# Position bias of the first attention stage: from a TensorE matmul to a VectorE add

**Trace summary.** The page is one execution under the profiler, slowest core; times in us unless marked ns, Lnnn a source line. Parts: engine busy times, 40 slices in busy tenths (PEclk is TensorE's granted clock), DMA queues, the critical chain, the costliest instruction groups (busy, mean ns, idle before and its releaser), DMA issues. The chain is left out here.

```text
span 2594.1 us, 53062 instructions
## 1 busy us (share of the span) xinstructions
PE 1983.5 (76%) x17102; PEld 1512.1 (58%) x17103; DVE 1652.4 (64%) x5862; ACT 1440.9 (56%) x3660; POOL 578.8 (22%) x670
## 2 busy tenths in 40 slices
PE   4898898768999987999999956776776765077730
PEld 3555565465676766888888844554544544066530
DVE  1444444444776764666666639999999996456652
ACT  1777777515998973555555526666666661234320
POOL 1000000011100101111111102222222223773656
PEclk7999999857999997999999976666666665589975
DMA  4000000060000000000000000000000001565532
GB/s 93 6 5 4 5 5 4 3 259 25 18 10 10 10 18 7 2 0 0 0 0 0 0 11 5 5 5 4 5 4 5 3 0 35 160 210 183 181 116 60
DMA packets 92362, 95.53 MB, mean 37 GB/s; under 512 B 24338, under 2 KB 68546, under 8 KB 90178
## 3 DMA queue, kind: packets, MB, share of 16 engines
q1 hardware_dynamic: 74818, 60.31, 7.6%
q0 software_dynamic: 8192, 16.79, 2.2%
q10 hardware_dynamic: 9216, 16.78, 1.7%
HBM read 49.79 MB, written 44.06 MB: 36 GB/s over the span
## 5 line engine op out<-in xcount | busy, mean ns | idle before, releaser
L950 DVE TENSOR_TENSOR f_hidden_low<-f_hidden,f_hidden_high 128x512 f16<-128x512 f32 x256 | 184.4, 725 | 109.3 <-ACT f_hidden_high L1067 108.5
L1297 ACT ACTIVATE s_ex<-s_bank,s_nmx 128x128 f32<-128x128 f32 x512 | 145.9, 368 | 160.9 <-DVE s_nmx L1252 160.9
L1523 POOL TENSOR_TENSOR c_sc<-c_over,c_ex 128x512 f32<-128x512 bf16 x128 | 148.7, 1162 | 376.8 <-DVE c_over L1601 326.6
L1662 ACT ACTIVATE c_ex<-c_sc,c_nmx 128x128 f32<-128x128 f32 x512 | 163.6, 391 | 67.1 <-POOL c_sc L1523 42.9
L429 DVE TENSOR_REDUCE nmx<-bank 128x4 f32<-128x512 f32 x128 | 88.6, 692 | 155.0 <-PE bank L601 154.8
L1063 ACT ACTIVATE f_hidden<-f_up,f_b 128x512 f32<-128x512 f32 x256 | 174.8, 683 | 22.2 <-PE f_up L1020 22.0
L1191 POOL TENSOR_TENSOR s_rstd<-s_mom,s_neghalf 128x1 f32<-128x1 f32 x128 | 70.2, 548 | 490.6 <-DVE s_mom L179 490.6
L498 ACT ACTIVATE eh<-bank,nmx 128x128 f32<-128x128 f32 x512 | 147.2, 381 | 55.3 <-DVE nmx L429 55.3
L1032 PE MATMUL f_down<-f_w_high,f_hidden_high 128*128 128x128 f16 x1024 | 174.8, 219 | 1.5 <-DVE f_hidden_low L950 1.5
L1032 PE MATMUL f_down<-f_w_high,f_hidden_low 128*128 128x128 f16 x1024 | 174.8, 219 | 0.0
L1032 PE MATMUL f_down<-f_w_low,f_hidden_high 128*128 128x128 f16 x1024 | 174.8, 219 | 0.0
(11 more groups left out here) (375 smaller groups left out, 5701.5 us busy)
## 6 DMA issues: line engine op xcount, KB each, us to landing
slots_in<-r_zeros SPq DMA_DIRECT2D x16, 1024.0 KB
e_xg<-slots_in SPq DMA_DIRECT2D x64, 256.0 KB
slots_out<-e_yo ACTq DMA_DIRECT2D x64, 256.0 KB
f_w<-in_L_ffn_W SPq DMA_DIRECT2D x16, 256.0 KB, 3.0
e_staged<-in_L_ffn_keys SPq DMA_DIRECT2D x16, 256.0 KB, 3.6
e_staged<-in_L_ffn_values SPq DMA_DIRECT2D x16, 256.0 KB, 3.7
xres<-in_x SPq DMA_DIRECT2D x4, 512.0 KB, 6.3
cx<-in_ctx SPq DMA_DIRECT2D x32, 64.0 KB, 1.8
```

The costliest lines, as they stand in the source:

```text
L950: eng.tensor_tensor(hidden_parts[1][:, n % RING, c, :], hidden[:, n % RING, c, :], hidden_parts[0][:, n % RING, c, :], ALU.subtract).then_ ...
L1297: m = act.activation(ex[:, s, h * P:(h + 1) * P], bank[s][g % 2][:, h % HG * P:(h % HG + 1) * P], ACT.Exp, bias=nmx[:, s, h:h + 1])
L1523: pool.tensor_tensor(sc[:, s, g * 512:(g + 1) * 512].rearrange("p (h k) -> p h k", h=HG), over[:, s, :, :], ex[:, s, :].rearrange("p (h k) ...
L1662: m = act.activation(ex[:, s, h % HG * P:(h % HG + 1) * P], sc[:, s, h * P:(h + 1) * P], ACT.Exp, bias=nmx[:, s, h:h + 1])
```

**Timings so far.**

| what | value |
|---|---|
| device time, median of 3 | 2590.89 us |
| profiled execution | 2595.95 us, span 2594.1 us |
| TensorE matmul busy | 1983.5 us (76%) |
| TensorE weight load busy | 1512.1 us (58%) |
| VectorE busy | 1652.4 us (64%) |
| ScalarE busy | 1440.9 us (56%) |
| GpSimd busy | 578.8 us (22%) |

**Task.**

```python
# 32 sequences, 16 heads, 8 channels per head
q = (x @ w_q.T).reshape(B, S, N_HEADS, D_K)
k = (x @ w_k.T).reshape(B, S, N_HEADS, D_K)
v = (x @ w_v.T).reshape(B, S, N_HEADS, D_K)
scores = jnp.einsum('bqhd,bkhd->bhqk', q, k) / math.sqrt(D_K)
scores = scores + _position_bias(S, rel_bias_table)[None]
attn = jax.nn.softmax(scores, axis=-1)
out = jnp.einsum('bhqk,bkhd->bqhd', attn, v).reshape(B, S, D_MODEL)
return out @ w_o.T

# the decoder
x = x + _L0_attn_ref(_layernorm(x, axis=-1), ...)
x = x + _L0_xattn_ref(_layernorm(x, axis=-1), ctx_1024, ctx_1024, ...)
...
```

**Patch.** The bias is expanded once, ahead of the loop, into a float32 table in SBUF (`btab`, 128 x 2048), by the same two matmuls per group and a ScalarE copy. For every sequence and group, TensorE then writes only the scores to the bank; VectorE adds the table while moving them to SBUF (into `eh`), and takes the maxima from there; ScalarE takes the exponentials from `eh` in place. The bank is free for group `g + 2` once the add is done. The lists are drawn up with a `PERIOD` of 13.0 in place of 14.5 and with the new steps. Two pairs of semaphores (`qk` and `v`) become one with two counts.

```diff
-    PERIOD = 14.5
+    PERIOD = 13.0
...
+        btab = sb("btab", [P, H * P])
...
-                ("pe", ("scores", g), 0.7, [("act", "spread")] if g == 0 else [("act", "value")] if g == 1 else
-                 [("act", ("exps", g - 2))]),
-                ("dve", ("row_max", g), 0.65, [("pe", ("scores", g))]),
+                ("pe", ("scores", g), 0.3, [("act", "spread")] if g == 0 else [("act", "value")] if g == 1 else
+                 [("dve", ("biased", g - 2))]),
+                ("dve", ("biased", g), 0.7, [("pe", ("scores", g))]),
+                ("dve", ("row_max", g), 0.65, [("dve", ("biased", g))]),
                 ("act", ("exps", g), 1.1, [("dve", ("row_max", g))]))] +
             [task for g in range(NG) for task in (
                 ("pe", ("turn_weights", g), 0.5,
-                 [("act", ("exps", g)), ("act", ("exps", g + 2) if g < 2 else ("weights", g - 2))]),
+                 [("act", ("exps", g)), ("dve", ("biased", g + 2)) if g < 2 else ("act", ("weights", g - 2))]),
...
             dve.wait_ge(x_in, 64)
+            dve.wait_ge(table_ready, NG)
...
+            def biased(s, i, g):
+                dve.wait_ge(t.sh_ps.sem[s], t.sh_ps.at(i, g))
+                dve.tensor_tensor(eh[:, s, g * 512:(g + 1) * 512], bank[s][g % 2][:, :],
+                                  btab[:, g * 512:(g + 1) * 512], ALU.add).then_inc(t.biased.sem[s], 1)
+
             def row_max(s, i, g):
-                dve.wait_ge(t.sh_ps.sem[s], t.sh_ps.at(i, g))
+                dve.wait_ge(t.biased.sem[s], t.biased.at(i, g))
                 dve.tensor_reduce(nmx[:, s, g * HG:(g + 1) * HG],
-                                  bank[s][g % 2][:, :].rearrange("p (h k) -> p h k", h=HG),
+                                  eh[:, s, g * 512:(g + 1) * 512].rearrange("p (h k) -> p h k", h=HG),
                                   AX_X, ALU.max, negate=True).then_inc(t.nmx.sem[s], 1)
...
+            for g in range(NG):
+                act.wait_ge(table_ps, g + 1)
+                act.copy(btab[:, g * 512:(g + 1) * 512], bank[3][g % 2][:, :]).then_inc(table_ready, 1)
...
-                    m = act.activation(eh[:, s, h * P:(h + 1) * P], bank[s][g % 2][:, h % HG * P:(h % HG + 1) * P],
+                    m = act.activation(eh[:, s, h * P:(h + 1) * P], eh[:, s, h * P:(h + 1) * P],
                                        ACT.Exp, bias=nmx[:, s, h:h + 1])
...
             pe.wait_ge(bias_in, 32)
+            for g in range(NG):
+                if g >= 2:
+                    pe.wait_ge(table_ready, g - 1)
+                for part in range(2):
+                    m = pe.matmul(bank[3][g % 2][:, :], flip16[:, :], bias[:, part, g * 512:(g + 1) * 512],
+                                  start=part == 0, stop=part == 1)
+                m.then_inc(table_ps, 1)
+            pe.wait_ge(table_ready, NG)
...
             def scores(s, i, g):
...
                 if g >= 2:
-                    pe.wait_ge(t.eh.sem[s], t.eh.at(i, g - 2))
+                    pe.wait_ge(t.biased.sem[s], t.biased.at(i, g - 2))
                     pe.sem_inc(tgate, 1)
                 out = bank[s][g % 2]
-                for part in range(2):
-                    pe.matmul(out[:, :], flip16[:, :], bias[:, part, g * 512:(g + 1) * 512],
-                              start=part == 0, stop=False, skip_group_check=True)
                 r = slice(32 * g, 32 * g + 32)
                 for j in range(HG):
                     m = pe.matmul(out[:, j * P:(j + 1) * P], qs[r, s, j * P:(j + 1) * P],
-                                  ks[r, s, j * P:(j + 1) * P], start=False, stop=True,
-                                  skip_group_check=True, tile_position=(32 * g, 0))
+                                  ks[r, s, j * P:(j + 1) * P], start=True, stop=True, tile_position=(32 * g, 0))
...
             def turn_weights(s, i, g):
 
+                pe.wait_ge(t.eh.sem[s], t.eh.at(i, g))
+                pe.sem_inc(tgate, 1)
                 if g < 2:
-                    pe.wait_ge(t.eh.sem[s], t.eh.at(i, g + 2))
+                    pe.wait_ge(t.biased.sem[s], t.biased.at(i, g + 2))
```

More of the change, by code:

```diff
@@ L247, in layer0_attention @@
         rel_ps, rel_ready, fold_ps, fold_ready = sem("rel_ps"), sem("rel_ready"), sem("fold_ps"), sem("fold_ready")
+        table_ps, table_ready = sem("table_ps"), sem("table_ready")
         consts, consts_g, act_consts = sem("consts"), sem("consts_g"), sem("act_consts")
@@ L252, in layer0_attention @@
         t = stages(nc, "a0", SL, (
-            "var", "rstd", "xn", "xt_ps", "xt", "v_ps", "v", "low", "qk",
+            "var", "rstd", "xn", "xt_ps", "xt", "v_ps", "low",
             "o_ps", "o", "ot_ps", "ao", "aot_ps", "aot", "x1_ps", "x1",
-            "s_ps", "vo_ps", "e", "vo", "x2_ps", "colmax"), ("sh_ps", "nmx", "eh", "pt_ps", "pt"), ("qk_ps", "high", "spread_ps", "cg_ps", "cg"))
+            "s_ps", "vo_ps", "e", "vo", "x2_ps", "colmax"), ("sh_ps", "biased", "nmx", "eh", "pt_ps", "pt"), ("qk_ps", "high", "spread_ps", "qkv", "cg_ps", "cg"))
         def normed(n, before):
@@ L367, in _ @@
         def _(dve):
-            open_stages(dve, t.var, t.xn, t.low, t.nmx, t.colmax, t.ao, t.vo, t.x1)
+            open_stages(dve, t.var, t.xn, t.low, t.biased, t.nmx, t.colmax, t.ao, t.vo, t.x1)
             dve.wait_ge(w_in, 16 * 22)
@@ L465, in _ @@
             run(dve, order["dve"], TURNS, {
-                "norm": norm, "centre": centre, "low": low, "row_max": row_max,
+                "norm": norm, "centre": centre, "low": low, "biased": biased, "row_max": row_max,
                 "divide": divide, "add1": add1, "col_max": col_max, "scale_v": scale_v, "add2": add2}, steps, SL * 6)
@@ L470, in _ @@
         def _(act):
-            open_stages(act, t.xt, t.high, t.qk, t.v, t.eh, t.pt, t.o, t.aot, t.cg, t.e)
+            open_stages(act, t.xt, t.high, t.qkv, t.eh, t.pt, t.o, t.aot, t.cg, t.e)
             act.wait_ge(consts_g, 5)
             act.wait_ge(fold_ready, 6)
+            for g in range(NG):
+                act.wait_ge(table_ps, g + 1)
+                act.copy(btab[:, g * 512:(g + 1) * 512], bank[3][g % 2][:, :]).then_inc(table_ready, 1)
             def turned(s, i, n):
@@ L487, in spread @@
                 act.wait_ge(t.spread_ps.sem[s], t.spread_ps.at(i, 1))
-                act.copy(ks[:, s, :], bank[s][0][:, :]).then_inc(t.qk.sem[s], 1)
+                act.copy(ks[:, s, :], bank[s][0][:, :]).then_inc(t.qkv.sem[s], 1)
             def value(s, i):
@@ L492, in value @@
                 act.copy(va[:, s, :, 0:DH], bank[s][1][:, 0:P].rearrange("p (h d) -> p h d", h=H)
-                         ).then_inc(t.v.sem[s], 1)
+                         ).then_inc(t.qkv.sem[s], 1)
             def exps(s, i, g):
@@ L579, in value @@
             def value(s, i):
-                pe.wait_ge(t.qk.sem[s], t.qk.at(i))
+                pe.wait_ge(t.qkv.sem[s], t.qkv.at(i, 0))
                 pe.matmul(bank[s][1][:, 0:P], xt[:, s, :], wv[:, :], start=True, stop=True
@@ L586, in scores @@
                 if g == 0:
-                    pe.wait_ge(t.qk.sem[s], t.qk.at(i))
+                    pe.wait_ge(t.qkv.sem[s], t.qkv.at(i, 0))
                     pe.sem_inc(tgate, 1)
                 if g == 1:
-                    pe.wait_ge(t.v.sem[s], t.v.at(i))
+                    pe.wait_ge(t.qkv.sem[s], t.qkv.at(i, 1))
                     pe.sem_inc(tgate, 1)
                 if g >= 2:
-                    pe.wait_ge(t.eh.sem[s], t.eh.at(i, g - 2))
+                    pe.wait_ge(t.biased.sem[s], t.biased.at(i, g - 2))
                     pe.sem_inc(tgate, 1)
                 out = bank[s][g % 2]
-                for part in range(2):
-                    pe.matmul(out[:, :], flip16[:, :], bias[:, part, g * 512:(g + 1) * 512],
-                              start=part == 0, stop=False, skip_group_check=True)
                 r = slice(32 * g, 32 * g + 32)
```

**After the run.** New time over old: 0.972, so faster.

The kernel after takes 2521.88 us (median of 4 runs, 2516.77 to 2526.45); beside it the kernel before took 2593.93 us (median of 4, 2590.57 to 2598.68). The ratio is 0.972, with a 95% interval of 0.9692 to 0.9749: faster, by 72 us.

The account below looks back on a forecast made before the run. TensorE was taken to bound the touched stage before the change, and no engine plainly after it. A gain of 39 us over 32 sequences, less about 4 us for the table, made net 35 us: 2556 us, range 2534 to 2588.

Parts of the forecast that it names:

- TensorE sets the pace: In the touched stage of the kernel before: TensorE busy 52.59 of 60 us, 12.2 us of each 13.93 us sequence.
- 2.4 us of busy time removed: Bias matmuls, eight to a sequence: 74.3 us over 248 of them, so 2.4 us of TensorE removed per sequence.
- will not pack as tightly: Touched stage after the change: three in-order queues of about 10 us pack less tightly than 12.2 in 13.93; 12.7 us a sequence.
- 9.8 us of work: TensorE's work per sequence after the change, beside 10.3 us of ScalarE and 10.1 us of VectorE.
- 39 us forecast for the stage: Gain over the touched stage: 32 sequences, each 1.23 us shorter.
- The add: Four VectorE adds of 128x512 per sequence, priced like a reduce out of PSUM at 0.69 us each, 2.8 us together.
- maxima waiting on adds: VectorE in each sequence: estimated 0.5 us more because the maxima wait for the adds.
- The exponentials, taken as unchanged: ScalarE's exponentials, 381 ns each, were to take the same time when reading SBUF.
- The earlier hand-back: Score banks are handed back after the add, not after maximum and exponentials, so TensorE's wait shrinks; no size given.
- The table at the start, 4 us lost: Before the first sequence: four copies of 0.59 us in turn with eight matmuls at clock 0.55, about 4 us lost.

**Why the time fell twice as far as predicted.**

**The main cause.** Each engine goes through a fixed list of steps, and the lists are drawn up for an assumed time per sequence, the constant `PERIOD`. The touched stage ends at 449.0 us instead of 514.2. Of these 65.2 us, 38.7 come from the order of the steps: the kernel before, with nothing changed but this constant (13.0 in place of 14.5), ended the stage at 475.5 us and took 2547.16 us in all against 2589.02 for the kernel before beside it. TensorE's idle time for a sequence fell with it from 1.42 to 0.36 us. The other 26.5 us come with the bias add on VectorE, and in the runs made only with its two effects together, less work on TensorE and earlier free banks. Taking the bias matmuls out alone, with the lists for 13.0, ended the stage at 482.4 us, 6.9 later than with them in. Adding on VectorE and freeing the banks early while the matmuls stayed as dead work ended it at 494.5, 19.0 later. Neither of these two kernels had lists drawn up for its own work, so what each effect alone could give in a fitting order is not shown.

**"TensorE sets the pace": wrong for the kernel before.** The prediction read this off a busy share of 52.59 in 60 us. But TensorE then stopped in nearly every sequence, 1.0 us for exponentials and 0.5 us for a centred row, and these waits were made by the order of its list: with the lists for 13.0 they went, and only then was TensorE full, busy 291.38 of 300 us. With the old lists and the bias matmuls left out, a sequence took 13.46 us against 13.79, 0.33 us for 2.4 us of busy time removed; there the waits for the exponentials stayed (30.1 us in 300) and the granted clock fell from 0.99 to 0.84.

**The step that failed: that three in-order queues of about 10 us "will not pack as tightly" as the old ones, 12.7 us for a sequence.** The prediction took the looseness of the old kernel as given, thought three engines of about 10 us would do worse, and gave the lists for 13.0 no price, although the diff has that constant in its first line. Measured was 11.63 us in the middle of the stage and 11.71 on average. TensorE was idle 1.09 us for a sequence (27.91 of 300 us, times 11.71), where 12.7 against 9.8 us of work meant 2.9. In the sum, the 39 us forecast for the stage became 65. That the lists matter as much in the new kernel was measured with the same code drawn up for 13.75: 12.72 us for a sequence and 2543.9 us in all. That this is close to the 12.7 forecast is a coincidence: TensorE was busy 11.10 us and idle 1.62 there, not 9.8 and 2.9.

**The work removed and added: the add right, three terms off.** The add was put at 0.69 us and took 0.684. The 0.5 us a sequence for maxima waiting on adds did not come (1.2 us in the whole stage). The exponentials, taken as unchanged, cost 0.5 us more for a sequence when read from SBUF. TensorE's busy time for a sequence fell from 12.37 to 10.62 us, not to 9.8. Busy times of neighbouring matmuls overlap, so 74.3 us of busy bias matmuls are not 74.3 us of TensorE (a pair of them in the trace of before starts at 309.68 us and lasts 0.59, and the scores behind it start at 310.20): put back into the kernel after as dead work, they added 1.45 us of busy time for a sequence, not 2.4.

**The earlier hand-back: right, but left without a number.** It was named as a shrinking wait. With the banks freed late again, in the new kernel with lists for 13.75, the stage ended 26.6 us later than with the early hand-back at the same constant, and the whole gain over the kernel before was 0.3%. There the idle time of TensorE for a sequence differs by only 0.14 us and its busy time, with the same matmuls, by 0.73: what the early hand-back saved stands mostly in the busy time, at a granted clock of 0.91 against 0.86. The lists of the two differ too.

**The table at the start, 4 us lost: wrong at the end of the chain.** The first statistics start 5.8 us later, but the first sequence leaves its first residual add 0.9 us earlier. In the kernel before it had to wait for GpSimd, which was busy with other preparations until 43.5 us, and then for ScalarE's table load of 1.28 us; both are out of its way in the kernel after, where ScalarE's first copy for this sequence starts only 1.6 us later (48.55 against 46.98). The last 2.5 us are made up in the steps that follow; which of them gave it is not shown.

**The clock: no term in the time of a sequence.** Between 100 and 400 us the granted clock was 0.99 in the kernel before and 0.98 in the kernel after, nearly the same. With the bias matmuls left out and the banks freed late, in the lists for 13.0, it was granted 0.87, and four transposes of the head outputs there took 1.11 us where the kernel after needs 0.60. The Trainium skill says of the clock (TensorE: Matmul & The Clock Gate, in "What's actually happening") that the default state is throttled and that activity releases the throttle; the runs agree in the direction, 1.00 with TensorE busy 291.38 of 300 us and 0.87 with the bias matmuls gone. TensorE's total busy time does not tell the kernel with 0.87 from the kernel after with 0.98, 272.58 of 300 us against 272.09; what does is not shown.

**The repeating gap.** The Trainium skill (Perfetto Trace Analysis, "Optimization Strategy") says that the same gap repeating on the engine that should be saturated can mean too few buffers. In the kernel before, the gap ahead of the last score group came 22 times in 300 us and was a wait for a bank; yet it vanished with the same two banks for a slot, by order alone. For this gap the measurement decides for the order.

The rest lies outside this stage and is left unexplained: 13.9 us between the two profiled executions, some 7 us if the stage's 65.2 are taken from the 72 between the medians.

**What to carry to other kernels.**

Where engines run through fixed lists, a busy share of 90% does not show that the engine sets the pace: look whether its remaining gaps repeat at the same step, and try a new order before moving work, since one constant was worth 38.7 us here. When a change moves work and redraws the lists too, price them apart; run the old work in the new order. And work taken off an engine need not be a gain when what it waits for comes no earlier: without the bias matmuls, the banks still freed late, the time turned into waits and into a lower clock of TensorE.

**What the runs showed of the hardware.**

Taking work away from TensorE can make the rest of its work slower: without the bias matmuls and with late banks the granted clock was 0.87, with them 1.00, on the same lists, and the stage was 6.9 us longer although eight matmuls of 512 columns a sequence were gone. On the old lists it was 0.84 without them and 0.99 with them. Exponentials of 128 x 128 took 398 ns out of SBUF and 381 ns out of PSUM, whereas VectorE's maxima over 128 x 512 took 680 ns out of SBUF and 692 ns out of PSUM.
